# Attention row maxima of two heads reduced in one instruction from two banks, in a fused attention and MX feed-forward kernel

## What was changed

The three shared score banks become max_ps, two adjacent banks for the row maxima's scores alone, and exp_ps, one bank for the exponentials' scores; in the last 6 steps that hold exponentials, where no row maxima are left, these rotate over all three. The four maximum units of a step (two matmuls, one 128 x 512 reduction each) become two (four matmuls, one 128 x 1024 reduction to 128 x 4 each), after the first and third units of exponential scores. On VectorE the first reduction moves behind the feed-forward's block maximum, exponent and inverse. The maxima's split stands at the head of GpSimd's step, their transposes and copy come one step sooner (lag 4), in the last slots of the step or ahead of them, and the queries' groups move from steps 0, 2, 4 to 1, 2, 5 of a batch.

```diff
@@ -58,7 +58,7 @@
 LAG_LOW = -3
 LAG_HIGH = 2
 LAG_NEG = 4
-LAG_M = 5
+LAG_M = 4
 LAG_EXP = 6
 LAG_PV = LAG_EXP + 1
 LAG_OT = (LAG_EXP + 5, LAG_EXP + 9)
@@ -150,7 +150,9 @@
         wscale = [sb(f"wscale{i}", [P, WB], BF16) for i in range(3)]
         wmax, wexp = sb("wmax", [P, WB], F32), sb("wexp", [P, WB], F32)
 
-        scores_ps = [ps(f"scores{i}", [P, 2 * S]) for i in range(3)]
+        max_ps = ps("max_ps", [P, NC * 2 * S])
+        exp_ps = ps("exp_ps", [P, 2 * S])
+        late_ps = (exp_ps[:, :], max_ps[:, 0:2 * S], max_ps[:, 2 * S:4 * S])
         gate_ps = ps("gate_ps", [P, IB])
         up_ps = ps("up_ps", [P, IB])
         abank = ps("abank", [P, 512])
@@ -286,7 +288,7 @@
                 for group in range(3):
                     if b < len(DELAYS) and s == LAG_QT + KV * b + DELAYS[b] + group:
                         return 3 * b + group
-                    if b >= len(DELAYS) and s == LAG_QT + KV * b + 2 * group:
+                    if b >= len(DELAYS) and s == LAG_QT + KV * b + (1, 2, 5)[group]:
                         return 3 * b + group
             return None
 
@@ -303,10 +305,14 @@
 
             i = q_group(s)
             if i is not None:
-                return [("q", i), None]
+                q = ("q", i)
+            else:
+                q = None
             i = half_batch(s, LAG_M)
             if i is not None:
-                return [("m", i), None]
+                return [q, ("m", i)]
+            if q is not None:
+                return [q, None]
             for half in range(2):
                 b = batch(s, LAG_OT[half])
                 if b is not None:
@@ -328,16 +334,15 @@
 
             return g + LAG_PV <= W_STEPS[-1] + 2
 
-        s_bank, s_before, in_bank = {}, {}, {}
-        for s in range(FIRST, LAST):
-            for n in range(4):
-                for kind, g in (("exp", stage(s, LAG_EXP)), ("max", stage(s, 0))):
-                    if g is not None:
-                        unit = (kind, 4 * g + n)
-                        i = len(s_bank) % len(scores_ps)
-                        s_bank[unit], s_before[unit], in_bank[i] = scores_ps[i], in_bank.get(i), unit
-
-
+        def exp_bank(unit):
+
+            late = unit - 4 * (STEPS - LAG_EXP)
+            return late_ps[late % 3] if late >= 0 else exp_ps[:, :]
+
+        def exp_before(unit):
+
+            late = unit - 4 * (STEPS - LAG_EXP)
+            return unit - 1 if late <= 0 else unit - 3 if late >= 3 else None
 
         a_order, f_order = [], []
         for s in range(FIRST, LAST):
@@ -378,7 +383,7 @@
                     if b >= 2:
 
                         sp.wait_ge(sexp_ready, 4 * (KV * (b - 2) + 4))
-                        sp.wait_ge(smax_ready, 4 * (KV * (b - 2) + 4))
+                        sp.wait_ge(smax_ready, 2 * (KV * (b - 2) + 4))
                     for t in range(6):
                         rows = slice(D * t, D * t + D)
                         qsrc = q_scratch[b, Q_TERMS[t], 0:E, :].rearrange("(h d) s -> d h s", d=D)
@@ -434,6 +439,18 @@
                 return t.rearrange("p (n o) -> p n o", o=1).broadcast_to([P, n, BLK])
 
             for s in range(FIRST, LAST):
+                b = half_batch(s, LAG_NEG)
+                if b is not None:
+                    negmax = nm[:, b // 2 % 2, :, b % 2 * HH:b % 2 * HH + HH]
+                    pool.wait_ge(max_done, 2 * 4 * (b + 1))
+                    pool.wait_ge(m_transposed, b)
+                    gp.tensor_copy(ns[:, :, 0, :], negmax).then_inc(n_one, 1)
+                    pool.wait_ge(n_one, b + 1)
+                    gp.tensor_tensor(nres[:, :, :], negmax, ns[:, :, 0, :], ALU.subtract).then_inc(n_res, 1)
+                    pool.wait_ge(n_res, b + 1)
+                    gp.tensor_copy(ns[:, :, 1, :], nres[:, :, :]).then_inc(n_two, 1)
+                    pool.wait_ge(n_two, b + 1)
+                    gp.tensor_tensor(ns[:, :, 2, :], nres[:, :, :], ns[:, :, 1, :], ALU.subtract).then_inc(n_three, 1)
                 v = stage(s, LAG_FFN + 1)
                 if v is not None:
                     pool.wait_ge(u_inved, v + 1)
@@ -465,18 +482,6 @@
                     pool.wait_ge(l2_rstd, b + 1)
                     for c in range(NC):
                         gp.tensor_scalar(shift2[:, c:c + 1], meanvar2[:, c, 0:1], -1.0, rstd2[:, c:c + 1], ALU.mult, ALU.mult).then_inc(l2_shift, 1)
-                b = half_batch(s, LAG_NEG)
-                if b is not None:
-                    negmax = nm[:, b // 2 % 2, :, b % 2 * HH:b % 2 * HH + HH]
-                    pool.wait_ge(max_done, 4 * 4 * (b + 1))
-                    pool.wait_ge(m_transposed, b)
-                    gp.tensor_copy(ns[:, :, 0, :], negmax).then_inc(n_one, 1)
-                    pool.wait_ge(n_one, b + 1)
-                    gp.tensor_tensor(nres[:, :, :], negmax, ns[:, :, 0, :], ALU.subtract).then_inc(n_res, 1)
-                    pool.wait_ge(n_res, b + 1)
-                    gp.tensor_copy(ns[:, :, 1, :], nres[:, :, :]).then_inc(n_two, 1)
-                    pool.wait_ge(n_two, b + 1)
-                    gp.tensor_tensor(ns[:, :, 2, :], nres[:, :, :], ns[:, :, 1, :], ALU.subtract).then_inc(n_three, 1)
                 v = stage(s, LAG_FFN + 1)
                 if v is not None:
                     pool.wait_ge(u8c_done, v + 1)
@@ -527,7 +532,7 @@
                     act.wait_ge(pv_done, g - 1)
                 tc, hp = n // 2, n % 2
                 act.wait_ge(sexp_ready, 4 * g + n + 1)
-                sc.activation(pt[g % 2][:, tc, hp * 512:hp * 512 + 512], s_bank["exp", 4 * g + n][:, :], ACT.Exp,
+                sc.activation(pt[g % 2][:, tc, hp * 512:hp * 512 + 512], exp_bank(4 * g + n), ACT.Exp,
                               scale=float(D) ** -0.5).then_inc(exp_done, 1)
 
             def q_term(use, term):
@@ -626,6 +631,9 @@
                         sc.activation(wd[:, k % 2 * 8:k % 2 * 8 + 8, k // 2 * P:k // 2 * P + P],
                                       wbank[n % 2].rearrange("p (c i) -> p c i", c=8), ACT.Copy).then_inc(w_placed, 1)
                 exps(s, 3)
+                m_copy = half_batch(s, LAG_M) is not None and uses[0] is None
+                if m_copy:
+                    extra(uses[1])
                 if values_last(s) and not in_q(s):
                     attended(s)
                 t = tile(s, LAG_LN2)
@@ -638,7 +646,8 @@
                     attended(s)
                 else:
                     q_term(uses[0], 2)
-                extra(uses[1])
+                if not m_copy:
+                    extra(uses[1])
                 b = early(s, LAG_LN)
                 if b is not None:
                     act.wait_ge(ln_shift, 2 * (b + 1))
@@ -672,18 +681,18 @@
                 return ve.tensor_scalar(out_.bitcast(U32), in_.bitcast(U32), -1.0, float((254 - power) << 23),
                                         ALU.mult, ALU.add)
 
-            def row_max(s, n):
+            def row_max(s, hp):
 
                 g = stage(s, 0)
                 if g is None:
                     return
-                b, hp, c = g // KV, n // 2, n % 2
-                if n == 0 and g % 4 == 0 and b >= 2:
+                b = g // KV
+                if hp == 0 and g % 4 == 0 and b >= 2:
                     dve.wait_ge(n_res, 2 * (b - 2) + g % KV // 4 + 1)
-                dve.wait_ge(smax_ready, 4 * g + n + 1)
+                dve.wait_ge(smax_ready, 2 * g + hp + 1)
                 h = G * (g % KV) + 2 * hp
-                scores = s_bank["max", 4 * g + n][:, :].rearrange("p (h s) -> p h s", h=2)
-                ve.tensor_reduce(nm[:, b % 2, c, h:h + 2], scores, AX.X, ALU.max, negate=True).then_inc(max_done, 1)
+                ve.tensor_reduce(nm[:, b % 2, :, h:h + 2], max_ps[:, :].rearrange("p (c h s) -> p c h s", c=NC, h=2),
+                                 AX.X, ALU.max, negate=True).then_inc(max_done, 1)
 
             def normalise_heads(use):
 
@@ -757,11 +766,6 @@
                 uses = extra_uses(s)
                 vg, vb = stage(s, LAG_FFN), stage(s, LAG_FFN + 1)
                 t = tile(s, LAG_LN2)
-                row_max(s, 0)
-                weights_max(s)
-                weights_exponent(s)
-                weights_scale(s)
-                weights_clip(s)
                 v = stage(s, LAG_DOWN + 1)
                 if v == STEPS - 1:
                     dve.wait_ge(down_done, v + 1)
@@ -792,14 +796,19 @@
                     for c in range(NC):
                         dve.wait_ge(l2_stats, NC * bs + c + 1)
                         ve.bn_aggr(meanvar2[:, c], stats2[:, c]).then_inc(l2_aggr, 1)
-                row_max(s, 1)
+                row_max(s, 0)
+                weights_max(s)
+                weights_exponent(s)
+                weights_scale(s)
+                weights_clip(s)
+                if stage(s, 0) is not None:
+                    clip_u(s)
                 if vg is not None:
                     dve.wait_ge(th_done, vg + 1)
                     dve.wait_ge(u_done, vg)
```

(48 more changed lines are left out.)

## The computation

```python
x = x + xattn(layernorm(x), ctx, ctx)     # softmax(q k^T / 4) v, 32 heads
x = x + ffn(layernorm(x))                 # I = 2048
# ffn(x): mx_linear(silu(mx_linear(x, w_gate)) * mx_linear(x, w_up), w_down)
# mx_linear(x, w): x and w rounded to a tiny float per block of 32 with a shared exponent, then x @ w^T
```

## Where the time went without the edit

| | |
|---|---|
| median of 3 runs | 590.98 us (589.53 to 592.05) |
| profiled execution, its own time | 589.26 us |
| its span | 587.5 us |
| VectorE busy | 513.5 us (87%) |
| TensorE matmul busy | 471.5 us (80%) |
| ScalarE busy | 364.1 us (62%) |
| GpSimd busy | 341.4 us (58%) |
| mean granted TensorE clock | 0.961 of full speed |

### One profiled run, no edit

One profiled execution on the slowest core, in us unless ns is written; L12 is line 12 of the kernel. 1 busy time (PEld: TensorE's weight loads), 2 busy tenths in 40 slices (PEclk: granted clock), 3 DMA queues, 4 the chain that ended last, 5 costly groups with the idle time before them and its releaser, 6 DMA issues. The chain is left out here.

```text
span 587.5 us, 10675 instructions
## 1 busy us (share of the span) xinstructions
PE 471.5 (80%) x3360; PEld 239.7 (41%) x3360; DVE 513.5 (87%) x1001; ACT 364.1 (62%) x667; POOL 341.4 (58%) x396
## 2 busy tenths in 40 slices
PE   0525555776788999999999989989999998986785
PEld 0213332333344454545455445545454553432331
DVE  5997998999886989989998989999999998687874
ACT  7545355667775776776686658666666657743431
POOL 5786665655542547655655555564655557567664
PEclk9999999787898999999999989999999999997987
DMA  6397696399019503920690287029304100000001
GB/s 228 138 181 191 174 158 133 112 180 136 3 45 158 50 1 101 145 43 19 126 125 20 80 94 61 20 70 126 48 2 64 14 19 2 20 19 1 20 18 37
DMA packets 62263, 46.70 MB, mean 79 GB/s; under 512 B 4096, under 2 KB 52992, under 8 KB 62208
## 3 DMA queue, kind: packets, MB, share of 16 engines
q1 hardware_dynamic: 54800, 32.52, 36.7%
q10 hardware_dynamic: 7408, 13.50, 7.8%
HBM read 33.55 MB, written 12.06 MB: 78 GB/s over the span
## 5 line engine op out<-in xcount | busy, mean ns | idle before, releaser
L686 DVE TENSOR_REDUCE nm<-scores 128x2 f32<-128x512 f32 x256 | 172.8, 683 | 22.3 <-PE scores L865 21.0
L530 ACT ACTIVATE pt<-scores 128x512 f32<-128x512 f32 x256 | 151.5, 596 | 52.5 <-PE scores L884 50.7
L441 POOL TENSOR_TENSOR ffn<-ffn,u_inv 128x512 fp8e4<-128x512 f32 x64 | 67.2, 1049 | 99.8 <-DVE u_inv L672 99.4
L865 PE MATMUL scores<-kT,qT 96*128 96x256 bf16 x512 | 105.6, 294 | 14.0 <-ACT pt L530 10.6
L884 PE MATMUL scores<-qT,kT 99*128 99x512 bf16 x256 | 100.7, 397 | 13.4 <-DMA qT<-mT 5.9
L484 POOL TENSOR_TENSOR ffn<-ffn,u_exp 128x512 bf16<-128x512 fp8e4 x64 | 67.3, 1051 | 29.6 <-DVE ffn L754 29.6
L865 PEld LDWEIGHTS scores<-kT,qT 96*128 96x128 bf16 x512 | 50.8, 105 | 61.3 <-ACT pt L530 20.6
L450 POOL TENSOR_TENSOR ffn<-ffn,wscale 128x1024 bf16<-128x1024 bf16 x24 | 45.7, 1902 | 50.1 <-DVE ffn L746 50.0
L1020 PE MATMUL wabs<-wT,ffn 128*128 128x512 bf16 x256 | 68.7, 392 | 1.4 <-ACT ffn L605 1.4
L969 PE MATMUL gate_ps<-wT,ffn 128*128 128x512 bf16 x256 | 67.3, 385 | 1.5 <-DVE ffn L799 1.5
L996 PE MATMUL up_ps<-wT,ffn 128*128 128x512 bf16 x256 | 67.6, 387 | 0.0
(11 more groups left out here) (85 smaller groups left out, 778.7 us busy)
## 6 DMA issues: line engine op xcount, KB each, us to landing
qT<-q_scratch SPq DMA_DIRECT2D x96, 128.0 KB, 7.1
q_scratch<-qTs SPq DMA_DIRECT2D x8, 960.0 KB, 5.0
xr<-in_x SPq DMA_DIRECT2D x8, 512.0 KB, 8.0
out<-xr SPq DMA_DIRECT2D x16, 256.0 KB, 2.1
xr<-in_L_ffn_w_gate ACTq DMA_DIRECT2D x6, 512.0 KB, 4.3
kT<-q_scratch SPq DMA_DIRECT2D x48, 64.0 KB, 10.1
xr<-in_L_ffn_w_up ACTq DMA_DIRECT2D x5, 512.0 KB, 9.5
xr<-in_L_ffn_w_down ACTq DMA_DIRECT2D x5, 512.0 KB, 4.0
```

The lines of the kernel that those rows point to most:

```text
L441: gp.tensor_tensor(blocks(u8), blocks(u[v % 2]), spread(u_inv[:, :]), ALU.mult, saturate=False).then_inc(u8_done, 1)
L530: sc.activation(pt[g % 2][:, tc, hp * 512:hp * 512 + 512], s_bank["exp", 4 * g + n][:, :], ACT.Exp, scale=float(D) ** -0.5).then_inc(exp_d ...
L686: ve.tensor_reduce(nm[:, b % 2, c, h:h + 2], scores, AX.X, ALU.max, negate=True).then_inc(max_done, 1)
L865: last = te.matmul(s_bank["max", 4 * g + n][:, j * S:j * S + S], qT[b % 2][0:KROWS, G * kv + 2 * hp + j, c * P:c * P + P], kT[b % 3][0:KRO ...
```

## Expected

The prediction took VectorE to set the length of a step, with the hand-over of score banks close behind. Its terms summed to 20 + 3 - 8 = 15 us less, giving 576 us, range 564 to 592.

## On the chip

The kernel now needs 6.6% more time.

The changed kernel takes 629.93 us (627.89 to 631.07), the kernel before 590.93 us beside it: a ratio of 1.0657 (95% interval 1.0619 to 1.0696), 39 us slower. The span of the profiled execution grew from 587.5 to 627.3 us.

What follows compares the result with a forecast made beforehand.

Steps and rivals of the forecast that it cites:

- The only wait that is added is that of the exponentials' scores for their one bank, and the waits for reductions have no cause any more: Score banks: exponentials' scores now wait for one bank, 0.12 us a step; their 11.8 us of waits for reductions lose their cause.
- VectorE does 20 us less: Row-maxima reductions on VectorE: 256 of 0.683 us become 128 of 1.209 us, 174.8 to 154.8 us, 0.31 us a step.
- VectorE sets the length of a step, with the hand-over of banks close behind: From 200 to 300 us: VectorE, 94% busy with hardly a gap, bounds the step; score banks' hand-over close behind; no separate size.
- The exponentials' single bank, put at 0.12 us in each of 64 steps, 8 us in all: Exponentials' scores: units can't follow in under 1.08 us; uncovered where ScalarE does a hyperbolic tangent or copy first, 8 us added.
- the strongest way to a slower kernel, at 606 us: Exponentials' single bank costs TensorE 0.15 us at each of 256 units, 38 us against 23 won; chance of slower 0.15.
- The earlier maxima and the lost waits of the exponentials' scores, put at 3 us: Exponentials' scores: shorter waits for the maxima's DMA (9.2 us), none for reductions (11.8 us); only 3 us counted, TensorE having spare time.

## Looking back

### Why the prediction was wrong

The main cause of the 39 us is the hand-over of the row maxima. Two units of 128 x 512 in banks that took turns became one unit in a pair of banks that has no second buffer: TensorE can't begin the next four matmuls until the whole 1.22 us reduction has ended. With all else kept (the queries' groups in their old steps, the same number and size of instructions on both engines), two buffers instead of one (each unit then writes and reads a single bank twice over, so that the maxima of half of the queries are left out) took the kernel from 627.9 to 603.7 us, 24.2 us; the steps that hold both row maxima and feed-forward fell from 304.2 to 286.3 us, back to the 286.7 of the kernel before. A kernel that writes and reads one bank twice over but keeps the one buffer stayed at 304.7 us there. The change had brought these steps to 310.6 us; the other 6.4 us came back with the queries' groups.

- *The only wait that is added is that of the exponentials' scores for their one bank, and the waits for reductions have no cause any more.* This step failed, and it gave the forecast its wrong sign. The exponentials' scores indeed no longer wait for a reduction, but the maxima's own hand-over was put at nothing: their matmuls stood 2.1 us for reductions before and 34.8 us after, and the one buffer cost 24.2 us where 15 us in all were to be gained. TensorE works in order, so the time is lost to the values', down and gate products behind the waiting unit too. The Trainium skill (PSUM — Partial Sum Buffer, section Engine vs sequencer instructions) states that matmuls start and complete in program order; the trace agrees, as in one step of the changed kernel no matmul starts between 349.17 and 350.26 us, while the maxima's unit waits.
- *VectorE does 20 us less.* Mis-sized by more than half. The recorded time of a reduction isn't the time that it takes from VectorE: where no wait stands between, the next instruction starts 0.60 us after the start of a 128 x 512 reduction (median), though 0.68 is recorded, and 1.13 us after that of a 128 x 1024 one, though 1.22 is recorded. The first fence is VectorE before, the second after.

```profile
289.32 0.68 DVE L810 TENSOR_TENSOR ffn<-ffn,up_ps 128x512 f32<-128x512 f32 x1
289.91 0.68 DVE L686 TENSOR_REDUCE nm<-scores 128x2 f32<-128x512 f32 x1
290.51 1.27 DVE L827 BATCH_NORM_STATS2 stats<-xr 128x6 f32<-128x512 f32 x2
```

```profile
312.43 1.22 DVE L694 TENSOR_REDUCE nm<-max_ps 128x4 f32<-128x1024 f32 x1
313.56 1.28 DVE L836 BATCH_NORM_STATS2 stats<-xr 128x6 f32<-128x512 f32 x2
```

  So 256 x 0.60 - 128 x 1.13 = 9 us is what merging can save by this estimate, and VectorE's busy time, which counts overlaps once, fell by 4.7 us. The Trainium skill (Vector Engine (DVE) Microarchitecture Reference, section 5.2 Measured stream behaviour on trn2) gives about 75 ns for each instruction on top of its stream of elements; the trace agrees, with 2 x 0.60 - 1.13 = 0.07 us saved by each merged pair.
- *VectorE sets the length of a step, with the hand-over of banks close behind.* Not borne out. Even with two buffers for the maxima, the steps with row maxima and feed-forward took 286.3 us against 286.7 before: of the 6 us that merging could save in these 44 steps, by the same estimate, none shows. TensorE's matmuls had been recorded as busy as VectorE, 96% and 94% of 200 to 300 us; what sets the step then was not isolated.
- *The exponentials' single bank, put at 0.12 us in each of 64 steps, 8 us in all.* The total came out near that, by luck. Taking a second bank for them gave back 8.1 us, and giving one bank to the exponentials and two to the maxima in the kernel before cost 1.2%. But the loss isn't spread over the steps: of the 22.5 us that matmuls waited for exponentials in the changed kernel, 21.2 lie ahead of 199 us, where the first gate product starts, so with no gate, up or down product between the units yet, and 1.3 in all 44 steps with row maxima and feed-forward. The single bank was also taken for the strongest way to a slower kernel, at 606 us, and wasn't.
- *The earlier maxima and the lost waits of the exponentials' scores, put at 3 us.* The waits for the DMA of the maxima did go. The 9.2 us read for them from 200 to 480 us of the kernel before, and the 11.8 us for reductions, were waits of weight loads; the matmuls themselves had stood 3.9 and 3.8 us there. But the queries' groups, moved with the maxima, put the store of the queries directly ahead of the loads that the next steps need. The new places of the split, transposes, copy and queries' groups, put alone into the kernel before, cost 2.2%. In the changed kernel less of that shows: putting the groups back took 629.9 to 627.9 us, 6.4 us gained in the steps with row maxima and feed-forward and 3.8 lost ahead of them. With two buffers for the maxima it showed again, 611.7 (607.7 to 617.1) against 603.7 us.

The granted TensorE clock is not the cause, though it fell from 0.961 to 0.917 over the span: with two buffers and the queries' groups back it was lower still, 0.903, and the kernel 26 us faster than the changed one. In the steps with row maxima and feed-forward it was 0.99 of full speed before and after. The fall lies ahead of them, 0.91 before and 0.71 after; with the groups put back it was 0.84 there, and that stretch took no less time (210.0 against 206.2 us).

What stays open: about 12 us of loss remain with two buffers and the groups back (603.7 against 592.1 beside it). By the traces they lie ahead of the first step with row maxima and feed-forward, which begins at 206.9 us there and at 191.6 in the kernel before. A second bank for the exponentials was worth 6.8 us of that stretch beside one buffer for the maxima; whether the two gains add up was not run, as two buffers for both would need four banks, and the kernel has three for the scores. The rest may be VectorE's order or the larger units beside the weights' rounding; neither was isolated there; moving the changed kernel's first reduction ahead of the attention outputs' normalisation took only 0.7 us off that stretch (205.5 against 206.2).

### What to carry to other kernels

Before two buffers are merged into one larger instruction, write down for each buffer who waits for whom: one instruction over all of the buffers halves the hand-overs but makes producer and consumer take turns (24.2 us here), and on an engine that works in order everything queued behind waits too. Size the saving by start to start of instructions that follow each other without a wait, not by their recorded durations. And when a producer moves, look at which store its data goes out with, and what loads stand behind that store in the same queue.

### What was unexpected of the hardware

Instructions of VectorE that don't wait start before the end that is recorded for the one ahead, by 0.08 to 0.09 us here (0.60 against 0.68, 1.13 against 1.22), so that a group's recorded time overstates what its removal gives: 17.0 us of recorded reductions went, 4.7 us of busy time.
